# Layer 0's q and k projection from the second image on: one float32 product, or three float32r products on high and low parts of x

### What does this kernel compute?

```python
# layer 0
v = jnp.einsum('oc,bcn->bno', Wv, xf)
q = jnp.einsum('ic,bcn->bni', Wq, xf)          # inter = 64 channels
k = jnp.einsum('ic,bcn->bin', Wk, xf)
relation = jax.nn.softmax(jnp.einsum('bni,bim->bnm', q, k) / dist, axis=-1)
y = jnp.einsum('bnm,bmo->bno', relation, v)    # then Wu, batch norm over all images, relu(. + x)
# layer 1
h = group_norm(x);  q, k, v = split(qkv_w @ h + qkv_b)
attn = softmax(q^T k * scale);  out = x + proj_w @ (v attn^T) + proj_b
```

### What was edited?

For image 0 the projection stays one float32 product. From image 1 on, ScalarE copies a half of x (both channel halves, 128 x 1024) to a float32r high part; VectorE subtracts it from x for the first 128 channels and GpSimd for the other 128, which gives the low part; the projection is then `mm3` with high and low parts of the weights. High and low parts of x lie in the second halves of `in_hi` and `in_lo`, which stood free in layer 0. The second half's projection moves from one step to two steps behind the first, the doubling of k one step later, and the load of the next image's half now waits for both subtractions and not for the projection. The weights are split once at the start.

```diff
-QK = {(b, h): qk_step(b) + h for b in range(1, B) for h in range(2)}
+QK = {(b, h): qk_step(b) + 2 * h for b in range(1, B) for h in range(2)}
 QK_TAKEN = {key: step + 1 for key, step in QK.items()}
-QK_LO_TAKEN = {key: step + 2 for key, step in QK.items()}
-K_DOUBLED = {b: qk_step(b) + 3 for b in range(1, B)}
-
-X_LOAD = {(b, h): (2, 3)[h] if b == 2 else NT * (b - 2) + 1 + h for b in range(2, B) for h in range(2)}
+QK_LO_TAKEN = {(b, h): step + 2 - h for (b, h), step in QK.items()}
+K_DOUBLED = {b: qk_step(b) + 4 for b in range(1, B)}
+X_SPLIT = {(b, h): (0, 2)[h] if b == 1 else NT * (b - 1) + (-2, 1)[h]
+           for b in range(1, B) for h in range(2)}
+X_LO_TAKEN = {(b, h): (0, 2)[h] if b == 1 else NT * (b - 1) + (-1, 1)[h]
+              for b in range(1, B) for h in range(2)}
+
+X_LOAD = {(b, h): (3, 4)[h] if b == 2 else NT * (b - 2) + 2 * h
+          for b in range(2, B) for h in range(2)}
...
-        ut = sb("ut", [P, 2, C])
+        ut = gram_w
...
+        x_hi, x_lo = (a[:, 1, :].rearrange("p (k n) -> p k n", k=KC) for a in (in_hi, in_lo))
...
             def load_x(b, h):
 
-                sp.wait_ge(qk_proj, 2 * (b - 1) + h + 1)
+                if b == 1:
+                    sp.wait_ge(qk_proj, h + 1)
+                else:
+                    sp.wait_ge(x_lo_dve, 2 * (b - 2) + h + 1)
+                    sp.wait_ge(x_lo_pool, 2 * (b - 2) + h + 1)
...
-                pe.wait_ge(x_loaded[h], 16 * (b + 1))
-                for k in range(KC):
-                    last = mm(m_ps[:, h, :], wqk_raw[:, k, :], x_raw[:, k, half(h)],
-                              k == 0, k == KC - 1)
+                if b == 0:
...
+                else:
+                    pe.wait_ge(wqk_lo_done, 1)
+                    pe.wait_ge(x_lo_dve, 2 * (b - 1) + h + 1)
+                    for k in range(KC):
+                        if k > 0:
+                            pe.wait_ge(x_lo_pool, 2 * (b - 1) + h + 1)
+                        last = mm3(m_ps[:, h, :], wqk_hi[:, k, :], wqk_lo[:, k, :],
+                                   x_hi[:, k, :], x_lo[:, k, :], k == 0, k == KC - 1)
                 last.then_inc(qk_proj, 1)
...
+            def split_x(b, h):
+                act.wait_ge(x_loaded[h], 16 * (b + 1))
+                act.wait_ge(qk_proj, 2 * b + h)
+                copy(x_hi[:, :, :], x_raw[:, :, half(h)]).then_inc(x_hi_done, 1)
...
                 for b, h in at_step(QK_TAKEN, g):
                     take_qk(b, h)
+                for b, h in at_step(X_SPLIT, g):
+                    split_x(b, h)
...
                 for b, h in at_step(QK_LO_TAKEN, g):
                     take_qk_lo(b, h)
+                for b, h in at_step(X_LO_TAKEN, g):
+                    dve.wait_ge(x_hi_done, 2 * (b - 1) + h + 1)
+                    less_hi(x_lo[:, 0, :], x_raw[:, 0, half(h)], x_hi[:, 0, :]).then_inc(x_lo_dve, 1)
...
+                for b, h in at_step(X_LO_TAKEN, g):
+                    pool.wait_ge(x_hi_done, 2 * (b - 1) + h + 1)
+                    nc.gpsimd.tensor_tensor(x_lo[:, 1, :], x_raw[:, 1, half(h)],
+                                            x_hi[:, 1, :].bitcast(F32), ALU.subtract)\
+                        .then_inc(x_lo_pool, 1)
                 for b, pair in at_step(V_LO_TAKEN, g):
                     split_v_lo(b, pair)
```

More of the change, by code:

```diff
@@ L145, in attention_blocks @@
         u = sb("u", [P, KC, N])
-        ut = sb("ut", [P, 2, C])
         wqk_raw = sb("wqk_raw", [P, KC, P])
+        wqk_hi = sb("wqk_hi", [P, KC, P], F32R)
+        wqk_lo = sb("wqk_lo", [P, KC, P], F32R)
         w0_whole = sb("w0_whole", [P, KC, C])
@@ L203, in attention_blocks @@
                              "q_lo_done"))
+        wqk_hi_done, wqk_lo_done, x_hi_done, x_lo_dve, x_lo_pool = (
+            sem(s) for s in ("wqk_hi_done", "wqk_lo_done", "x_hi_done", "x_lo_dve", "x_lo_pool"))
         mean_set, shift_ps, shift_ready, tok_shifted, v_hi_done, v_lo_done = (
@@ L361, in project_qk @@
                     pe.wait_ge(q_lo_done, 2 * b + h - 1)
-                pe.wait_ge(x_loaded[h], 16 * (b + 1))
-                for k in range(KC):
-                    last = mm(m_ps[:, h, :], wqk_raw[:, k, :], x_raw[:, k, half(h)],
-                              k == 0, k == KC - 1)
+                if b == 0:
+                    pe.wait_ge(x_loaded[h], 16)
+                    for k in range(KC):
+                        last = mm(m_ps[:, h, :], wqk_raw[:, k, :], x_raw[:, k, half(h)],
+                                  k == 0, k == KC - 1)
+                else:
+                    pe.wait_ge(wqk_lo_done, 1)
+                    pe.wait_ge(x_lo_dve, 2 * (b - 1) + h + 1)
+                    for k in range(KC):
+                        if k > 0:
+                            pe.wait_ge(x_lo_pool, 2 * (b - 1) + h + 1)
+                        last = mm3(m_ps[:, h, :], wqk_hi[:, k, :], wqk_lo[:, k, :],
+                                   x_hi[:, k, :], x_lo[:, k, :], k == 0, k == KC - 1)
                 last.then_inc(qk_proj, 1)
@@ L691, in double_k0 @@
                 return copy(kt[0:INTER, part, half(h)], kt[INTER:P, part, half(h)].bitcast(F32))
+            act.wait_ge(wqk_loaded, 16)
+            copy(wqk_hi[:, :, :], wqk_raw[:, :, :]).then_inc(wqk_hi_done, 1)
             for h in range(2):
@@ L885, in _ @@
             nc.vector.memset(z[:, :, Z_TWICE + C:Z_LO].bitcast(F32), 1.0).then_inc(ones_set, 1)
+            dve.wait_ge(wqk_hi_done, 1)
+            less_hi(wqk_lo[:, :, :], wqk_raw[:, :, :], wqk_hi[:, :, :]).then_inc(wqk_lo_done, 1)
             for h in range(2):
```

### What does the profiler show before the change?

The page is one execution under the profiler, slowest core; times in us unless marked ns, Lnnn a source line. Parts: engine busy times, 40 slices in busy tenths (PEclk is TensorE's granted clock), DMA queues, the critical chain, the costliest instruction groups (busy, mean ns, idle before and its releaser), DMA issues.

```text
span 419.9 us, 7323 instructions; the slowest of 8 cores (413.8 to 419.9 us)
## 1 busy us (share of the span) xinstructions
PE 396.5 (94%) x2638; PEld 355.6 (85%) x2638; DVE 330.7 (79%) x527; ACT 270.2 (64%) x454; POOL 248.4 (59%) x145
## 2 busy tenths in 40 slices
PE   6697799999999999999999999999999997999995
PEld 4356779988997999899889979999999986888984
DVE  1299799988979899699889969999882366577983
ACT  2375896788578868767777877697665334335641
POOL 0365899696679678776958877698555001011421
PEclk9699899999999999999999999999999996999999
DMA  7939758857864885487568545856752000034443
GB/s 180 282 83 282 193 131 259 214 116 177 222 189 102 246 218 139 121 253 192 130 194 224 147 112 146 225 117 145 213 130 68 2 0 0 2 82 99 104 106 112
DMA packets 52531, 62.55 MB, mean 149 GB/s; under 512 B 5584, under 2 KB 45648, under 8 KB 52048
## 3 DMA queue, kind: packets, MB, share of 16 engines
q1 hardware_dynamic: 51952, 61.04, 56.3%
q10 hardware_dynamic: 544, 1.05, 0.8%
HBM read 19.60 MB, written 1.05 MB: 49 GB/s over the span
## 4 chain that ended last, share of the span: by engine, by line
PE 82%; DVE 7%; DMA 5%; ACT 2%; issue 2%; SPq 2%; POOL 1%; ACTq 0%; DVEq 0%
PE a_ps L349 45%; PE s_ps L349 18%; PE m_ps L349 17%; DMA x_raw<-x_dram 2%; DMA pt<-turned 2%; DVE turned L826 2%; SPq L297 1%; DVE neg_max L1002 1%; DVE pt_lo L836 1%; PE s_ps L479 1%; ACT pexp L755 1%; DVE pexp L813 1%; POOL in_lo L1058 1%; ACT kt L645 1%; DVE kt L989 0%
## 5 line engine op out<-in xcount | busy, mean ns | idle before, releaser
L1058 POOL TENSOR_TENSOR pt_lo<-pt,pt_hi 128x1024 fp32r<-128x1024 f32 (+2 forms) x51 | 115.6, 2267 | 94.8 <-ACT pt_hi L645 94.4
L826 DVE STREAM_TRANSPOSE turned<-pexp 128x1024 f32<-128x1024 f32 x72 | 149.2, 2073 | 3.7 <-ACT pexp L755 3.7
L349 PE MATMUL a_ps<-v,pt_hi 128*128 128x256 f32 x752 | 137.5, 283 | 3.3 <-POOL pt_lo L1058 2.6
L349 PEld LDWEIGHTS a_ps<-v,pt_hi 128*128 128x128 f32 x752 | 118.2, 190 | 7.5 <-POOL pt_lo L1058 3.5
L349 PE MATMUL a_ps<-v,pt_lo 128*128 128x256 f32 x376 | 106.2, 282 | 0.0
L684 ACT ACTIVATE pexp<-pexp,neg_max 128x1024 f32<-128x1024 f32 x64 | 73.5, 1149 | 37.7 <-DVE neg_max L818 37.6
L813 DVE CUSTOM_DVE_ANT_0 pexp<-s_ps,fixed 128x1024 f32<-128x1024 f32 x64 | 78.0, 1218 | 18.1 <-PE s_ps L349 18.0
L349 PE MATMUL s_ps<-kt,qs 128*128 128x512 f32 x256 | 77.2, 425 | 2.9 <-ACT kt L645 2.5
L645 ACT ACTIVATE pt_hi<-pt 128x1024 fp32r<-128x1024 f32 (+4 forms) x59 | 54.4, 935 | 28.3 <-DMA pt<-turned 25.9
L349 PEld LDWEIGHTS a_ps<-v,pt_lo 128*128 128x128 f32 x376 | 71.7, 191 | 0.0
L349 PE MATMUL a_ps<-v,in_hi 128*128 128x256 f32 x336 | 62.7, 287 | 2.8 <-POOL in_lo L1058 2.8
(11 more groups left out here) (125 smaller groups left out, 466.7 us busy)
## 6 DMA issues: line engine op xcount, KB each, us to landing
pt<-turned SPq DMA_DIRECT2D x288, 128.0 KB, 2.7
tok<-x_tok_dram SPq DMA_DIRECT2D x15, 512.0 KB, 6.4
x_raw<-x_dram SPq DMA_DIRECT2D x14, 512.0 KB, 4.7
kt<-kt SPq DMA_DIRECT2D x7, 512.0 KB, 4.9
x_raw<-x_dram ACTq DMA_DIRECT2D x2, 512.0 KB, 7.7
tok<-qkv_w_dram SPq DMA_DIRECT2D x1, 768.0 KB, 5.0
out_dram<-u SPq DMA_DIRECT2D x3, 256.0 KB, 2.9
fixed<-consts_dram SPq DMA_DIRECT2D x1, 576.0 KB, 13.5
```

Source lines behind the costliest of these rows:

```text
L349: return nc.tensor.matmul(o, a, b, start=start, stop=stop)
L826: nc.vector.transpose(turned_32[:, slot, :, :, :].rearrange("p q a c -> p a q c"), pexp[:, n % 2, :].rearrange("p (a r q) -> p a q r", a=N ...
L1058: nc.gpsimd.tensor_tensor(by_quadrants(pt_lo, layer, n, part), by_chunks(layer, n, part), by_quadrants(pt_hi, layer, n, part).bitcast(F32) ...
```

### How fast was the old version?

| What | Value |
| --- | --- |
| Time, median of 3 runs | 423.62 us (423.16 to 439.25) |
| Profiled execution, its own time | 421.67 us |
| Its span on the slowest core (core 0) | 419.9 us |
| PE busy (TensorE matmul) | 396.5 us, 94% |
| DVE busy (VectorE) | 330.7 us, 79% |
| ACT busy (ScalarE) | 270.2 us, 64% |
| POOL busy (GpSimd) | 248.4 us, 59% |
| The chain that ended last: PE, DVE, DMA | 82%, 7%, 5% |

### What happened to the run time?

Slower: a run takes 8.4% more time than it did.

| What | Before | After |
| --- | --- | --- |
| Median time | 423.62 us (5 runs) | 460.29 us (5 runs) |
| Ratio after / before | | 1.084, 95% interval 1.078 to 1.089 |
| Span of cores at a mean granted clock of 0.945 or more, median | 420.3 us (102 cores, 14 executions) | 443.9 us (16 cores, 5 executions) |
| Span of cores at a lower mean clock, median | 436.0 us (10 cores) | 457.6 us (24 cores) |

The change made the kernel slower by 8.4%. The spans of before are those of its 14 executions beside the first four experiments. I therefore compare cores at nearly the full clock wherever I explain a difference, and come back to the clock at the end. On those cores the change costs 23.6 us.

What follows compares the result with a forecast made beforehand. TensorE was taken to bound the kernel between 60 and 300 us. Saving 4.5 us, less 0.7 for stalls and 1.0 for the beginning, gave -2.8 us: 420.8 us, range 416.5 to 425.5.

Steps and rivals of the forecast that it cites:

- TensorE bounds the kernel, and what leaves it shortens the span nearly one for one.: From 60 to 300 us: TensorE busy 39.80 of 40 us between 140 and 180, so fourteen halves save 4.5 us.
- The price of the products: Each projection half from image 1 on: 1.72 us before, 1.40 for six float32r products, saving 0.32 us.
- The durations of the added work: Per half: a ScalarE copy of about 1.05 us, a VectorE subtraction of about 0.7, a GpSimd one of about 1.3.
- I count 0.1 us of stall on TensorE per image.: Steps that split x and hold q's and k's low parts: 0.1 us stall per image, under 1 us in all.
- I count 1 us in the beginning.: From 20 to 60 us: image 1's two subtractions (1.4 us) nearly on the path, ScalarE waiting for x's load; 1 us.
- The rival: Around each projection VectorE is late, TensorE waits 1.4 us per image, the start costs 2 more: 431 us; no own chance given.

Runs made afterwards that it cites:

- the first four experiments: Changed kernel with image 1 as before (435.3 us), ScalarE's second copy ahead of z (434.4), both edits (423.2); kernel before with new steps in float32 (425.24 us).

### Why was the prediction wrong?

I forecast 420.8 us, no change of note; measured were 460.29. The main cause: the new low parts hang on ScalarE's copy of x, which stands in its program order behind work that waits for others, and VectorE, GpSimd and TensorE wait for it in their own order, ahead of work that is ready. TensorE stood idle 11.0 us for low parts of x in the beginning and 2.2 us per image later (2.2 of 40 us in a window of the steady stream, 0.2 before). Beside it, image 1's scores waited 3.9 to 7.4 us for a DMA that doubles k, which the change moved one step later. Shown by, on cores at nearly the full clock: with image 1's projection and its steps put back to those of before, 443.9 us became 435.3; with ScalarE's second copy of x alone moved ahead of the two instructions that write the scaled values z, 443.9 became 434.4; with both edits 423.2, beside 420.3 for the kernel before. How the 8.6 us of image 1 divide between its low parts and its new steps is only estimated.

- "TensorE bounds the kernel, and what leaves it shortens the span nearly one for one." Right for the kernel before (39.8 of 40 us busy). But it holds only while nothing new makes TensorE wait, and there was no reserve for that.
- The price of the products, 1.72 us for a float32 half and 1.40 for six float32r products, a saving of 0.32. Right: between two halves with the same work, 9.30 us with float32 products became 8.96 with three (measured with order mended and VectorE's subtraction left out), 0.34 less. None of it reached the end in the changed kernel, as 2.2 us of new idle time stood against 0.68 us saved per image.
- The durations of the added work. ScalarE's copy was right at 1.05 us. VectorE's subtraction took 1.11 us in the mean instead of 0.7, GpSimd's 1.78 instead of 1.3. Alone VectorE's took 0.69 us; begun while GpSimd was at work it took 1.39 and ended 0.55 us after GpSimd. A rate read off an operation with one input in PSUM, the memory that TensorE writes (k from m_ps), didn't carry over to one with both in SBUF while GpSimd was at work.
- "I count 0.1 us of stall on TensorE per image." This is the step that failed for the steady stream: 2.2 us. I compared busy shares (VectorE 35.7 of 40, to stand near 95%), which say how much work fits in, and not whose instruction stands ahead of the new one. With ScalarE's copy moved, VectorE did stand at 38.1 of 40, 95%, and the spacing of the images was 37.6 us. The share was forecast about right (my own terms give 37.2 of 40) and was not the problem.
- "I count 1 us in the beginning." The second step that failed: 11.0 us idle on core 0, 15.7 us more from ScalarE's copy of image 0's k to image 2's projection (medians of eight cores, 52.3 and 36.6), 8.6 us at the end when image 1 is put back. I named a wait for the load of x; ScalarE waited for none there. What counted were tile 0's exponentials ahead of ScalarE's copy, four subtractions for v (5.42 us) ahead of GpSimd's, and the doubling of k, which I put at nothing though the change moves it one step later. With the new steps alone and float32 products the same stretch took 41.6 us, with a wait of 1.9 to 5.8 us for the doubled k; three kernels that kept the old steps for image 1 took 37.3 to 40.5. With GpSimd's first low part ahead of v in the changed kernel its wait of 3.1 us was gone and the stretch took 46.8, in one execution.
- The rival, VectorE late with the scores around each projection, 431 us: right that VectorE would be late, but by waiting (2.5 us per image), not by work, and too small at 1.4 us per image and 2 in the beginning. Its sum was loose too: seven times 1.4, plus 2, less 4.5 is 7.3 us, which makes 431 without the 0.8 us per image for GpSimd and 436.5 with it.
- The clock wasn't in the sum at all. In the profiled execution the slowest cores ended at 456.1 us at a mean clock of 0.90, the others at 442.5 to 446.8 at 0.96 to 0.97. So some 12 to 13 of the 36.7 us are the clock of pairs of cores.

### What carries over to other kernels?

When a change replaces one operand by several that other engines must make, write down for each engine which instruction stands ahead of the new one in its program order and what that one waits for; busy shares alone don't show it. An engine at nine tenths can take the work, but not a wait of 2.5 us, and where it stands between producer and consumer it hands that wait on many steps later. A pipeline's first round, where nothing is buffered yet, is worth its own sum: here the beginning, one image of seven, took over a third of the 23.6 us. And when a change moves several steps at once, time the moved steps alone and look at each stretch of that run: here its unchanged total hid a wait of 1.9 to 5.8 us in the beginning.

### What did the runs show of the hardware?

The granted clock of core 6 in the changed kernel, in stretches of 2 us (busy time of PE, PEld, DVE, ACT, POOL, then the clock):

```profile
126.00:128.00 2.00, 0.54 (x5) 0.33 (x3) 1.37 (x2) 1.98 (x3) 0.46 (x1) 1.00 0.79 253
128.00:130.00 2.00, 1.73 (x11) 1.64 (x12) 1.93 (x6) 0.24 (x2) 1.79 (x1) 1.00 0.83 191
130.00:132.00 2.00, 2.00 (x17) 1.95 (x16) 2.00 (x3) 1.93 (x5) 1.87 (x2) 1.00 0.80 152
132.00:134.00 2.00, 2.00 (x18) 2.00 (x17) 1.97 (x5) 1.39 (x2) 0.87 (x1) 0.92 0.67 187
134.00:136.00 2.00, 2.00 (x13) 1.82 (x12) 2.00 (x3) 1.97 (x5) 2.00 (x2) 0.81 0.97 233
```

After full clock and a TensorE that was idle (1.7 us ahead of the Gram tiles) and then full again, the clock fell to 0.81 and stayed there until about 290 us; the spacing of the images went to 42.9 us. This lies between the two levels, 1.2 and 2.4 GHz (0.50 and 1.00). The Trainium skill, "TensorE: Matmul & The Clock Gate", section "Seeing it yourself", tells of a peak-current limiter that takes a die to 13/16 of the clock once three of its cores run dense products. The value agrees (0.81); the rest differs here: it came to pairs of cores (6 and 7, in other executions 0 and 1, 2 and 3, or 4 and 5; in some both pairs of a die, at different mean clocks), not to a die as one, and the kernel before, with TensorE busy 39.8 of 40 us on core 0, mostly kept the full clock on all eight cores.

A pair of cores with a lowered mean clock (below 0.945) came in 5 of 5 executions of the changed kernel, 5 of 6 with image 1 projected as before, 5 of 6 with ScalarE's copy moved ahead of z and 3 of 5 with both edits. It came in 4 of 14 of the kernel before and 3 of 10 with float32 products at the new steps. The two kernels with a single execution each, GpSimd's low part ahead of v and VectorE's subtraction left out, didn't show it. So the split kernels meet it more often. Whether that is due to TensorE's gaps, to the denser products or to the added work of the other engines stays open: the kernel with both edits has few gaps left and still met it, but five executions are too few to place it.

The other fall was the lower level proper: on core 0 of the changed kernel the clock was 0.69 in the mean from 20 to 40 us, behind the waits of 5.1 and 3.1 us, and 0.50 (1.2 GHz) from 164 to 166 us behind a wait at the Gram tiles.
